# Plain second gathers with VectorE additions for half of the tokens of a mixture of experts

**Profile.** How to read it: one execution, slowest core, us unless ns; L and a number is a source line. 1 busy time by engine, 2 the same in 40 slices (tenths; PEclk the granted TensorE clock), 3 DMA queues, 4 the chain that set the end, 5 groups by cost and what they waited for, 6 DMA issues and landing times. The chain is left out here.

```text
span 1522.6 us, 26278 instructions
## 1 busy us (share of the span) xinstructions
PE 1431.2 (94%) x7936; PEld 1209.1 (79%) x7937; DVE 769.3 (51%) x1773; ACT 727.5 (48%) x1633; POOL 421.6 (28%) x413
## 2 busy tenths in 40 slices
PE   7999999999999999999999999699999679999990
PEld 5888888888888888888888887588888468887870
DVE  6555555655555555555555555345445423333333
ACT  5555555655665655656655655222222123333333
POOL 1221212212221221221212211143233433443385
PEclk9999999999999999999999999899999789999995
DMA  4111011011121111111112120745454476556499
GB/s 154 48 42 62 34 56 58 32 62 48 41 62 48 41 59 51 41 48 62 42 48 62 31 80 21 263 155 203 155 194 165 120 219 242 187 193 227 152 187 214
DMA packets 71979, 160.23 MB, mean 105 GB/s; under 512 B 14096, under 2 KB 14736, under 8 KB 69520
## 3 DMA queue, kind: packets, MB, share of 16 engines
q1 hardware_dynamic: 61168, 109.55, 22.2%
q0 software_dynamic: 10784, 50.36, 10.9%
HBM read 107.36 MB, written 52.52 MB: 105 GB/s over the span
## 5 line engine op out<-in xcount | busy, mean ns | idle before, releaser
L317 POOL TENSOR_TENSOR small<-small,half 128x4 f32<-128x4 f32 x193 | 194.6, 1008 | 761.9 <-DVE small L346 761.9
L434 DVE CUSTOM_DVE_ANT_0 logit<-score_ps,bias 128x128 f32<-128x128 f32 (+3 forms) x256 | 124.9, 488 | 156.7 <-PE score_ps L531 118.7
L269 ACT ACTIVATE prob<-logit,small 128x128 f32<-128x128 f32 (+3 forms) x256 | 144.2, 563 | 118.5 <-DVE small L434 114.6
L544 PEld LDWEIGHTS y_ps<-vs,prob_t 128*128 128x128 f32 x1280 | 174.8, 191 | 21.9 <-ACT prob_t L276 4.5
L544 PE MATMUL y_ps<-vs,prob_t 128*128 (+1 forms) x1280 | 185.0, 275 | 1.0 <-ACT prob_t L276 0.7
L276 ACT ACTIVATE prob_t<-prob_ps 128x128 f32<-128x128 f32 (+3 forms) x256 | 111.5, 436 | 53.3 <-PE prob_ps L537 52.2
L763 ACT ACTIVATE yt_hi<-turn_ps,subln 128x512 fp32r<-128x512 f32 x64 | 44.0, 688 | 170.4 <-PE turn_ps L1025 157.9
L537 PE MATMUL prob_ps<-ident,prob 128*128 128x128 f32 x640 | 112.8, 274 | 3.3 <-ACT prob L269 3.3
L1034 PE MATMUL out_ps<-w_hi,yt_hi 128*128 128x512 f32 x256 | 107.6, 421 | 6.3 <-DVE yt_lo L867 6.3
L488 PE MATMUL k_ps<-w_hi,x_hi 128*128 (+1 forms) x256 | 104.1, 407 | 5.8 <-DVE w_lo L385 5.8
L488 PE MATMUL v_ps<-w_hi,x_hi 128*128 (+1 forms) x256 | 107.0, 418 | 0.0
(11 more groups left out here) (185 smaller groups left out, 3264.3 us busy)
## 6 DMA issues: line engine op xcount, KB each, us to landing
y_scratch<-x_now SPq DMA_DIRECT2D x65, 256.0 KB, 2.9
x_raw<-in_x_t SPq DMA_DIRECT2D x64, 256.0 KB, 2.8
y_raw<-y_scratch SPq DMA_DIRECT2D x15, 1024.0 KB
w_raw<-in_w_experts POOLq DMA_DIRECT2D x7, 2048.0 KB, 8.3
w_hi<-in_w_experts POOLq DMA_DIRECT2D x7, 2048.0 KB, 8.3
w_raw<-in_w_all SPq DMA_DIRECT2D x16, 768.0 KB, 5.5
slots_y<-zeros SPq DMA_DIRECT2D x13, 768.0 KB
y_raw<-slots_x SPq DMA_DIRECT2D x39, 256.0 KB
```

What stands on the lines that cost most here:

```text
L269: nc.scalar.activation(prob[:, 0:width], logit[:, 0:width], ACT.Exp, scale=-1.0, bias=least[:, h:h + 1], accum_out=row_sum[:, (i % 2) * HG ...
L317: nc.gpsimd.tensor_tensor(r, ms, half[:, :], ALU.pow).then_inc(ready, 1)
L434: nc.vector.tensor_tensor_reduce(out=logit[:, 0:width], in0=score_ps[:, 0:width], in1=bias[:, h, T - width:T], scale=1.0, scalar=3e38, op0 ...
L544: mm = nc.tensor.matmul(y_ps[:, h * D:(h + 1) * D], prob_t[:, j * P:(j + 1) * P], one(vs[:, bass.ds(now, 1), j, h * D:(h + 1) * D]), start ...
```

**Starting point.**

| what | value |
|---|---|
| median of three runs | 1524.15 us (1523.88 to 1527.39) |
| profiled execution, its own time | 1524.27 us |
| span of its trace | 1522.6 us |
| mean granted TensorE clock | 0.974 |
| TensorE, VectorE, ScalarE, GpSimd busy | 94%, 51%, 48%, 28% |
| adding gathers of the first rows, L1242 | 16, from 1446.1 to 1474.5 us |
| adding gathers of the second rows, L1257 | 16, from 1476.4 to 1506.4 us, 6.0 us to landing (median) |
| output stores, L1198 | 16, from 1499.0 to 1519.9 us |

**Reference program.**

```python
x = layernorm(x + attention(x, Wq, Wk, Wv, Wproj, ...))   # 4 x 512 tokens, 512 channels, 16 heads of 128
x_flat = x.reshape(2048, 512)
top_vals, top_idx = jax.lax.top_k(x_flat @ w_router, 2)   # 8 experts, two per token
probs = softmax(top_vals)
w_tok = zeros((2048, 8)).at[rows, top_idx].add(probs)
h = square(relu(einsum('nc,ecd->ned', x_flat, w_fc)))
y = einsum('ned,edc->nec', h, w_proj)
out = layernorm(x_flat + einsum('nec,ne->nc', y, w_tok))  # mean and variance over 512 channels, eps 1e-5
```

**Modification.** The second gathers of tiles 0 to 7 stay as they are. Those of tiles 8 to 15 write plainly into the eight blocks of `w_raw`, the staging buffer for expert weights, which nothing reads any more at that point. VectorE adds each to its tile of `x1` before the statistics. GpSimd no longer waits for the first gathers of tiles 8 to 15; VectorE does, once. The scaled means of tiles 8 to 11 are made behind the statistics of tile 15 but ahead of their aggregate, where they stood behind it and behind its biased variance.

```diff
@@ -1123,7 +1123,7 @@
         second_gathered = [sem(f"second_gathered{t}") for t in range(GB)]
         first_gathered, end_stats_done = [sem("first_gathered0"), sem("first_gathered1")], sem("e_stats_done")
         end_var_ready, end_var_biased, end_rstd_ready = sem("e_var_ready"), sem("e_var_biased"), sem("e_rstd_ready")
-        mean_ready, fin_ready = sem("mean_ready"), sem("fin_ready")
+        mean_ready, fin_ready, rows_summed = sem("mean_ready"), sem("fin_ready"), sem("rows_summed")
         fin_stored = sem("fin_stored")
         g_slots = slots_g.rearrange("(k p) c -> k p c", p=P)
         y_slot = slots_y.rearrange("(k p) c -> k p c", p=P)
@@ -1250,13 +1250,16 @@
 
             pool.wait_ge(end_set_up, 1)
             for t in range(NT):
-                if t % GB == 0:
-                    pool.wait_ge(first_gathered[t // GB], 16 * GB)
-                if t >= GB:
-                    pool.wait_ge(second_gathered[t % GB], 16 * (t // GB))
-                pool.indirect_dma_start(x1[:, t, :], None, slots_y,
-                                        bass.IndirectOffsetOnAxis(ap=slot_y[:, 1, t:t + 1], axis=0),
-                                        compute_op=ALU.add).then_inc(second_gathered[t % GB], 16)
+                if t == 0:
+                    pool.wait_ge(first_gathered[0], 16 * GB)
+                second_row = bass.IndirectOffsetOnAxis(ap=slot_y[:, 1, t:t + 1], axis=0)
+                if t < GB:
+                    pool.indirect_dma_start(x1[:, t, :], None, slots_y, second_row, compute_op=ALU.add)\
+                        .then_inc(second_gathered[t], 16)
+                else:
+                    pool.wait_ge(second_gathered[t - GB], 16)
+                    pool.indirect_dma_start(w_raw[:, t - GB, :], None, slots_y, second_row)\
+                        .then_inc(second_gathered[t - GB], 16)
                 if t in BETWEEN:
                     end_inverse_std(t - 2 * RB, t - RB)
             end_inverse_std(NT - 2 * RB, NT - RB)
@@ -1361,15 +1364,22 @@
 
             for t in range(NT):
                 dve.wait_ge(second_gathered[t % GB], 16 * (t // GB + 1))
+                if t >= GB:
+                    if t == GB:
+                        dve.wait_ge(first_gathered[1], 16 * GB)
+                    nc.vector.tensor_tensor(x1[:, t, :], x1[:, t, :], w_raw[:, t - GB, :], ALU.add)\
+                        .then_inc(rows_summed, 1)
+                    dve.wait_ge(rows_summed, t - GB + 1)
                 nc.vector.bn_stats(end_stats[:, t % 2, :], x1[:, t, :]).then_inc(end_stats_done, 1)
                 if t >= 1:
                     bias_variance(t - 1)
                 if t in BETWEEN:
                     scale_mean(t - 2 * RB, t - RB)
+                if t == NT - 1:
+                    scale_mean(NT - 2 * RB, NT - RB)
                 dve.wait_ge(end_stats_done, t + 1)
                 nc.vector.bn_aggr(end_mean_var[:, t, :], end_stats[:, t % 2, :]).then_inc(end_var_ready, 1)
             bias_variance(NT - 1)
-            scale_mean(NT - 2 * RB, NT - RB)
             scale_mean(NT - RB, NT - 2)
             scale_mean(NT - 2, NT)
```

**After the run.** New time over old: 0.9969, so close to no change.

| | before | after |
|---|---|---|
| median of seven runs each | 1523.88 us (1522.62 to 1527.39) | 1518.76 us (1518.45 to 1519.41) |
| profiled execution, its own time | 1524.27 us | 1518.81 us |
| span of its trace | 1522.6 us | 1517.1 us |
| mean granted TensorE clock | 0.974 | 0.975 |

The ratio is 0.9969, 95% interval 0.9959 to 0.9979, so 0.31% faster: 4.7 us by the ratio (3.2 to 6.2 us), 5.1 us by the medians. The forecast was 1520.0 us within 1518.4 to 1523.4 us.

A forecast was written before the change was run, and what follows sets the result against it. The prediction took GpSimd's issuing of second gathers to pace the last 47 us; ScalarE's last eight tiles starting about 4.8 us earlier, less 0.7 us for late-landing gathers, left about 4.1 us: 1520.0 us, range 1518.4 to 1523.4 us.

The forecast's parts named there:

- The scaled means: Tail, ScalarE's last eight tiles: making the means earlier gives 0.3 us, as they still stand behind tile 15's arrival.
- GpSimd as the pace: Second gathers, tiles 8 to 15: plain ones cost GpSimd 1010 ns, not 1566 ns; last issue 3.9 us earlier.
- The plain gather lands sooner: Second gathers of tiles 8 to 15: they should land faster, not needing to read their destination; no size given.
- VectorE's time for a tile: Tiles 8 to 15: about 1.6 us each with the 0.69 us addition and a wait, reaching tile 15's statistics at 1508.2.
- gathers that land late beside the output stores: Tail, second gathers during the output stores: late landing may cost 0.7 us of the gain.
- The sum: ScalarE's last eight tiles start about 4.8 us earlier, near 1509.3; late-landing gathers may cost 0.7 us, leaving about 4.1 us.
- The way on which the time would not have fallen: Tail: plain gathers cost GpSimd as much and land no sooner, giving 1524.6 us; no separate chance stated.

**Why the prediction was right, and which sizes were off.**

The change makes the kernel 5.1 us faster, 1523.88 to 1518.76 us (ratio 0.9969, 0.9959 to 0.9979), and the main cause is that GpSimd, which paced the end, issues a plain gather in about 1.0 us where an adding one took 1.55 us. With the plain gathers kept and GpSimd slowed to the old pace by other work, the kernel was only 2.2 us faster than before, and ScalarE's last stretch, the normalising of the last eight tiles, started 36.13 us behind the first of the second gathers, against 33.24 us with the change and 37.76 us before. So 2.89 us of the 4.52 us that the end became shorter are the pace of the issuing.

**GpSimd as the pace, 0.56 us saved on each plain gather.** Taken from the kernel's own plain scatters (1.01 us against 1.57 us), this was forecast to bring the last issue 3.9 us forward. It came 3.85 us forward. The mean of the eight was 1.06 us: three that were held up by additions of VectorE took 1.17 to 1.21 us, the other five 0.96 to 1.03 us. The Trainium skill, "Collectives: The Full Stack", section "The bandwidth ceiling: the fold count and why AG ≠ RS ≠ AR", says of the reducing step of a ReduceScatter that its add needs two source reads and so two read descriptors for each chunk. This trace agrees in kind: the adding issue took 1.55 us and the plain one 0.96 to 1.03 us where nothing disturbed it, and the queue of GpSimd moved 512 packets fewer over the whole kernel (10784 before, 10272 after), 64 for each gather made plain.

**The plain gather lands sooner.** This was forecast without a size. The median from issue to landing went from 6.0 us to 4.7 us, and to 3.7 us where the gathers were issued at the old pace. In the run at the old pace the last gather was taken up by VectorE 4.73 us behind its issue instead of 6.54 us; that is 1.81 us. Less the addition of 0.73 us, with the 0.38 us of the scaled means made earlier and 0.17 us of earlier issue, this gives the 1.63 us by which ScalarE started earlier than before in that run. So the sooner landing is the smaller part of the gain, and it more than pays for the last addition. The two parts are not independent: the median landing was 3.7 us at the old pace, 4.1 us at a still slower one, 4.7 us with the change and 5.3 us with VectorE's additions left out. Whether the gathers crowd each other at the faster pace or meet the output stores is not shown.

**VectorE's time for a tile.** The forecast summed the new end along VectorE: 1.6 us a tile with the addition and no waiting from tile 8 on, and 0.7 us put in as a whole for gathers that land late beside the output stores. The additions of tiles 8 to 12 began 1.52 to 1.54 us apart, and VectorE then waited for two gathers, 0.73 and 0.31 us. From the addition of tile 8 to that of tile 15 it took 11.94 us: 10.90 us of work, where 11.2 us were forecast, and 1.04 us of waits, where 0.7 us were. Both terms were mis-sized, by 0.30 us too much and by 0.34 us too little, and by luck they cancel. Without the additions ScalarE's last stretch started another 1.33 us earlier, so VectorE's part in the end is real but is not alone: the end is now shared by GpSimd, VectorE and the transfers.

**The scaled means.** The change also makes the scaled means of tiles 8 to 11 ahead of the last tile's aggregate. This was forecast as 0.3 us, because they still stand behind the arrival of the last tile. Made alone, with all gathers adding, it shortened the interval from the last statistics to ScalarE's start by 0.38 us (1.23 to 0.85 us), and the time by nothing that can be measured (ratio 0.9999, 0.9990 to 1.0008).

**The sum.** ScalarE's last stretch was forecast 4.1 us earlier and began 4.52 us earlier, counted from the first of the second gathers. A small part of this is a slip in the forecast's sum: statistics at 1508.2 and an interval of 1.23 less 0.3 us give 1509.1 us for ScalarE's start, where it put 1509.3 us. The time fell by 5.1 us by the medians, 4.7 us (3.2 to 6.2 us) by the ratio, instead of 4.1 us. In the profiled executions, 5.5 us apart, 1.0 us of the difference lies ahead of that gather, where no code differs; it stood anywhere from 1473.3 to 1476.4 us in the seven kernels profiled, all of them alike up to there, and the execution of before had it latest. That share was not to be had from the change. The forecast had also held it likelier (0.54) that the time would stay within 0.3% than that it would fall by more (0.43); it fell by 0.31%, and with 0.21% to 0.41% the interval leaves open on which side of that line it lies.

The way on which the time would not have fallen, plain gathers as dear to issue as adding ones, did not come about: they took 1.06 us in the mean.

**What to carry to other kernels.**

Before the change GpSimd issued indirect transfers back to back, each taken up as it landed, and its issue time was the pace. An addition taken out of the transfer (1.55 to about 1.0 us) then gained more than VectorE's addition cost, because VectorE had been waiting for gathers. In another kernel, look for those waits first. Price a change of this kind from the nearest instruction of the same engine in the kernel's own profile, and then ask which engine is next: here VectorE's slack was nearly used up (1.52 us a tile against plain issues 1.3 to 1.5 us apart, 1.6 us in the mean with the powers that GpSimd makes between them). To tell two shortened things apart, put one back with idle work of the right length, and check in the trace that the length was right.

**What the runs showed of the hardware.**

An addition of VectorE with both inputs in on-chip memory holds up GpSimd instructions that start during it. In the changed kernel the three gather issues that began within an addition took 1.17 to 1.21 us, the other five 0.96 to 1.03 us, though an addition began 0.06 and 0.34 us into two of them; and a power operation on 128x2 that began 0.06 us into an addition took 1.15 us instead of 0.70 us. With the additions left out all eight issues took 0.95 to 1.03 us, and that power operation 0.70 us, though it began 0.06 us into a statistics operation, which has one input. The Trainium skill, "SBUF — State Buffer", section "Who interferes with whom", says that a VectorE operation with two such inputs contends with GpSimd instructions that read this memory; it infers that the generating of descriptors is spared. The first half agrees with the power operations (1.15 against 0.70 us); on the second the measurement differs for indirect gathers (1.2 against 0.96 us). These also read their row numbers from on-chip memory (`slot_y`), and whether that reading or the making of descriptors was held up, no run here separates.

Late in the tail the DMA engines are busy nearly all the time. This is one stretch of the changed kernel (its bounds and length in us, busy us and count of TensorE, its weight loads, VectorE, ScalarE and GpSimd, granted clock, DMA share, GB/s):

```profile
1498.00:1507.00 9.00, 0.00 (x0) 0.00 (x0) 7.79 (x24) 4.56 (x7) 4.97 (x5) 0.50 0.95 321
```

In the kernel before, the engines moved 227 GB/s between the same times at a share of 0.99, so they were as busy with less. VectorE is busy for 7.8 of 9 us here, and with its additions left out it waited up to 2.4 us for one gather: whether a faster VectorE or fewer output stores in this stretch would gain more was not tried.
